# Three of four row normalisations moved from VectorE and ScalarE to Pool in a graph-network layer

### What is the reference?

```python
h   = relu(layernorm(x))                        # per row, eps 1e-5
agg = segment_sum(edge_attr, dst, 50000)        # sum of the edges of each node
h   = concat([h, agg], axis=-1)                 # 50000 x 256
h   = relu(h @ W1 + b1)
h   = relu(h @ W2 + b2)
h   = h @ W3 + b3
out = x + layernorm(h) * gamma + beta           # float32
```

### What was edited?

`ACT_ROWS` goes from 2 to 1, so that ScalarE normalises row 0 alone. `normalise` moves from VectorE's program into Pool's and there handles rows 1 to 3; Pool waits for `rstd1` ahead of `keep_x` of the group after, and normalises behind it, ahead of the next load of x. VectorE's `x_stats` now waits for Pool's `s_hat` before it writes the statistics buffers again.

```diff
-ACT_ROWS = 2
+ACT_ROWS = 1
...
+            def await_normaliser(t):
+                if not there(t):
+                    return
+                pool.wait_ge(s_rstd1, t.g + 1)
+                wait_count(pool, s_xps, t.g - t.depth(PAIR) + 1)
+
+            def normalise(t):
+                if not there(t):
+                    return
+                x_rows_in = x_in[:, t.ring(X_BUFS), :].rearrange("p (r f) -> p r f", r=ROWS)
+                for r in range(ACT_ROWS, ROWS):
+                    last = pool.tensor_scalar(x_hat[:, t.ring(PAIR), r, :], x_rows_in[:, r, :],
+                                              mean_var[:, t.ring(PAIR), r, 0:1], rstd1[:, t.ring(PAIR), r:r + 1],
+                                              ALU.subtract, ALU.mult)
+                last.then_inc(s_hat, 1)
...
             def fast():
                 def turn(at):
                     wait_for_slot(at(LOAD_X_AHEAD))
+                    await_normaliser(at(2))
                     keep_x(at(3))
+                    normalise(at(2))
                     load_x(at(LOAD_X_AHEAD))
...
             def x_stats(t):
                 if not there(t):
                     return
+                wait_count(dve, s_hat, t.g - t.depth(PAIR) + 1)
                 dve.wait_ge(s_x[t.ring(X_BUFS)], (t.round(X_BUFS) + 1) * 16)
...
-            def normalise(t):
-                if not there(t):
-                    return
-                wait_count(dve, s_xps, t.g - t.depth(PAIR) + 1)
-                for r in range(ACT_ROWS, ROWS):
-                    last = dve.tensor_scalar(x_hat[:, t.ring(PAIR), r, :], x_rows_of(t)[:, r, :],
-                                             mean_var[:, t.ring(PAIR), r, 0:1], rstd1[:, t.ring(PAIR), r:r + 1],
-                                             ALU.subtract, ALU.mult)
-                last.then_inc(s_hat, 1)
...
                     low_x(at(1))
                     low_agg(at(1))
-                    normalise(at(2))
```

More of the change, by code:

```diff
@@ L464, in turn @@
                     load_x(t)
+                    await_normaliser(t)
                     keep_x(t)
+                    normalise(t)
                     add_and_store(t)
@@ L825, in turn @@
                     negative_mean(t)
-                    normalise(t)
                     low_x(t)
```

### What did one profiled run look like?

One profiled execution on the slowest core, in us unless ns is written; L12 is line 12 of the kernel. 1 busy time (PEld: TensorE's weight loads), 2 busy tenths in 40 slices (PEclk: granted clock), 3 DMA queues, 4 the chain that ended last, 5 costly groups with the idle time before them and its releaser, 6 DMA issues.

```text
span 576.8 us, 17424 instructions
## 1 busy us (share of the span) xinstructions
PE 547.0 (95%) x3594; PEld 458.8 (80%) x3595; DVE 496.8 (86%) x2008; ACT 493.0 (85%) x1668; POOL 366.9 (64%) x410
## 2 busy tenths in 40 slices
PE   4699999999999999999999999999999999999990
PEld 3268888888888888888888888888888888888770
DVE  4688898899899889889889999989899899988952
ACT  1049999999999999999999999999999999999881
POOL 4566666666676676676666666666666666667431
PEclk9999999999999999999999999999999999999995
DMA  7346666666666666676666666666666666666311
GB/s 228 86 135 199 194 197 201 203 198 204 189 209 198 195 202 191 192 207 184 192 208 190 188 190 200 193 205 195 189 198 196 192 196 194 198 194 206 102 39 51
DMA packets 133575, 105.65 MB, mean 183 GB/s; under 512 B 16385, under 2 KB 120876, under 8 KB 133552
## 3 DMA queue, kind: packets, MB, share of 16 engines
q1 hardware_dynamic: 117696, 53.86, 33.3%
q0 software_dynamic: 15856, 51.53, 27.8%
HBM read 79.73 MB, written 27.20 MB: 185 GB/s over the span
## 4 chain that ended last, share of the span: by engine, by line
PE 91%; DVE 1%; ACT 1%; POOL 1%; issue 1%; DMA 0%; ACTq 0%; POOLq 0%
PE agg_ps L930 30%; PE h_ps L953 15%; PE y_ps L963 15%; PE h_ps L943 8%; PE h_ps L945 8%; PE h_ps L944 8%; PE x_ps L919 7%; POOL dst_win L407 1%; DMA dst_win<-dst_table,block_i 0%; DVE x_hat L745 0%; ACT squares L546 0%; DVE dst_loc L698 0%; POOL result L290 0%; PE h_ps L889 0%; DVE result L790 0%
## 5 line engine op out<-in xcount | busy, mean ns | idle before, releaser
L290 POOL TENSOR_TENSOR result<-result,x_keep 128x512 f32<-128x512 f32 x97 | 122.5, 1263 | 105.9 <-DVE result L790 105.9
L930 PE MATMUL agg_ps<-one_hot,edges 128*128 128x64 f32 x1568 | 186.1, 272 | 0.6 <-DVE one_hot L771 0.6
L930 PEld LDWEIGHTS agg_ps<-one_hot,edges 128*128 128x128 f32 x1568 | 182.8, 192 | 1.2 <-DVE one_hot L771 1.2
L437 POOL TENSOR_TENSOR x_keep<-x_in,beta_all 128x512 f32 (+1 forms) x98 | 129.8, 1325 | 18.5 <-DVE x_hat L745 8.7
L963 PEld LDWEIGHTS y_ps<-w3c,h 128*128 128x128 f32 x784 | 102.8, 191 | 48.1 <-issue 45.9
L790 DVE SCALAR_TENSOR_TENSOR result<-y_ps,rstd,gamma_all 128x128 f32<-128x128 f32 x392 | 110.1, 343 | 2.2
L953 PE MATMUL h_ps<-h,w2s 128*128 128x512 f32 x196 | 105.6, 620 | 0.1
L963 PE MATMUL y_ps<-w3c,h 128*128 128x128 f32 x784 | 103.4, 275 | 1.4 <-ACT y_ps L538 1.4
L546 ACT ACTIVATE squares<-y_ps 128x128 f32<-128x128 f32 x392 | 102.1, 280 | 0.0
L763 DVE TENSOR_TENSOR agg_lo<-agg_ps,agg_hi 128x512 fp32r<-128x512 f32 x98 | 67.8, 691 | 39.5 <-ACT agg_hi L515 39.5
L295 POOL DMA_DIRECT2D out_dram<-result x97 | 54.7, 564 | 61.3 <-POOL result L290 47.1
(11 more groups left out here) (100 smaller groups left out, 753.2 us busy)
## 6 DMA issues: line engine op xcount, KB each, us to landing
edges<-in_edge_attr_dram SPq DMA_DIRECT2D x784, 64.0 KB, 2.2
x_in<-in_x_dram POOLq DMA_DIRECT2D x98, 256.0 KB, 3.4
out_dram<-result POOLq DMA_DIRECT2D x97, 256.0 KB, 2.6
dst_table<-in_dst_dram SPq DMA_DIRECT2D x1, 1552.0 KB
dst_i<-in_dst_dram SPq DMA_DIRECT2D x1, 195.3 KB
out_dram<-result SPq DMA_DIRECT2D x1, 168.0 KB
w<-in_L_gnn_W_dram SPq DMA_DIRECT2D x2, 64.0 KB, 5.6
dst_win<-dst_table,block_i POOLq DMA_INDIRECT x8
```

What stands on the lines that cost most here:

```text
L290: eng.tensor_tensor(r, r, kept(t), ALU.add).then_inc(s_out, 1)
L437: pool.tensor_tensor(kept(t), x_in[:, t.ring(X_BUFS), :].rearrange("p (r f) -> p r f", r=ROWS), beta_all[:, :].unsqueeze(1).to_broadcast([ ...
L930: last = pe.matmul(agg_ps[t.ring(PAIR)][:, w * WIN_NODES:(w + 1) * WIN_NODES], edges[:, t.ring(EDGE_BUFS), w, :], one_hot[:, t.ring(PAIR), ...
```

### How fast was the old version?

| what | value |
| --- | --- |
| median of 3 runs (range) | 581.85 us (578.03 to 582.57) |
| span of the profiled execution | 576.8 us |
| PE busy | 547.0 us (95%) |
| DVE busy | 496.8 us (86%) |
| ACT busy | 493.0 us (85%) |
| POOL busy | 366.9 us (64%) |
| PE's share of the chain that ended last | 91% |
| HBM traffic over the span | 185 GB/s |

### What was predicted before the run?

TensorE was taken to bound the steady part at 5.36 us a turn, with Pool's turn of 4.9 us fitting under it. No gain there plus 3 us at the start: 581.85 + 3 = about 585 us, range 579 to 600.

### What happened to the run time?

New time over old: 1.304, so slower.

| | before | after |
| --- | --- | --- |
| median | 580.11 us (4 runs) | 757.74 us (4 runs) |
| ratio after / before | | 1.304, 95% interval 1.299 to 1.309 |
| span of the profiled execution | 576.8 us | 756.0 us |
| POOL busy | 366.9 us (64%) | 640.2 us (85%) |
| PE busy | 547.0 us (95%) | 612.6 us (81%) |

The change costs 30%. The page of the kernel after: first the busy times, then the chain that ended last (shares of the span by engine, then by line; "issue" is time in which the engine waited for nothing that the profile shows).

What follows compares the result with a forecast made beforehand.

Steps and rivals of the forecast that it cites:

- TensorE bounds the kernel before, so nothing can be gained: Steady part: TensorE busy 100.00 of 100 us, 5.36 us a turn; the removed VectorE and ScalarE operations are off that path.
- A row operation on Pool costs about 0.3 us: Pool's loop turn: each of three moved row operations about 0.3 us, from a 295 ns select and a quarter-add of 316.
- Nothing else makes the operations longer: Pool's loop turn: unstated assumption; the main sum takes three operations at about 0.3 us, with no term for VectorE's accesses.
- the slower case: Pool's loop turn: row operations, also held up by VectorE, cost 0.55 us; about 610 us; chance of slower 0.38.
- Pool's other work is 3.67 us, and 0.3 us until the add's result can be stored: Pool's loop turn: add 1.263, keep 1.290, DMA issues 0.564 and 0.557 us, plus 0.3 us before the store.
- the forecast of 0.9: Pool's loop turn: three moved row operations of about 0.3 us; whole turn 4.9 us, under TensorE's 5.36.
- The start costs 3 us once: Kernel start: first x_hat waits for two keeps and three row operations, 3.6 us later, partly hidden; 3 us counted.
- The strongest way to a slower end: Steady part: at 0.55 us an operation Pool's turn is 5.62 us and bounds; about 610 us; chance of slower 0.38.

### Why the prediction missed

The prediction said 585 us, no change, because Pool would have room for three row operations. The time was 757.74 us, and the main cause is the length of those operations: 2.76 us a turn on Pool, on top of 4.38 us of its other serial work, makes 7.14 us where TensorE needs 5.39. Over 97 turns that is 170.4 of the 179.2 us by which the span grew. The prediction had 0.9 + 3.67 + 0.3 = 4.87 us for Pool's turn. Of the 2.27 us that were missing, 1.45 are the operations' own length, 0.41 their waiting beside VectorE's comparison, and 0.41 Pool's other work.

- **TensorE bounds the kernel before, so nothing can be gained.** This held. TensorE was busy for 100.00 of 100 us. With Pool's row work cut to one 16-column operation, VectorE's comparison replaced by an operation that does not collide with it, and all the new waits across engines kept, the turn was again 5.39 us, no less, although VectorE and ScalarE had been relieved. So the new waits by themselves do not set the pace either.
- **A row operation on Pool costs about 0.3 us.** This is the step that failed. The figure came from an affine select of the same shape (295 ns) and from a quarter of a 128x512 add (316 ns). The operation is a tensor_scalar with two column scalars and two arithmetic steps, and it takes 782 ns undisturbed; on VectorE, before, the same instruction had a median of 340 ns. With 16 columns it still took 417 ns on Pool, with constants in place of the column scalars 632 ns: about 430 ns for the columns (3.3 ns each), 200 fixed, 150 for the column scalars, as far as these few sizes tell. The scaling of the add was not absurd for its own kind: a two-input subtraction over two rows took 301 ns a row. But a tensor_scalar that does no more than subtract one column scalar took 592 ns for one row at its shortest, so it was the wrong kind of operation. The Trainium skill (GPSIMD Engine Reference, section 3.1) gives as a best case 1.8 cycles at 1.2 GHz an element, 1.5 ns, for a tight loop without data-dependent branches; with 128 columns that is an estimate of 0.19 us, to which a dispatch of two software hops comes. This case's runs show 3.3 ns a column for tensor_scalar, so here the measurement decides.
- **Nothing else makes the operations longer.** The sum had no term for it; only the slower case spoke of accesses that hold Pool up. VectorE's one_hot comparison, which reads two SBUF tiles, and Pool's operations kept each other waiting: 0.41 us a turn. With the comparison cut to 4 of 64 nodes the kernel took 718.13 us, 39.6 less. The Trainium skill (SBUF — State Buffer, section "Who interferes with whom") says that a VectorE instruction with two SBUF inputs contends with a GpSimd instruction that reads SBUF, and one with at most one SBUF input outside the two-port modes does not. The traces agree: in the kernel with one 16-column operation a turn on Pool, a one-input operation of about the same length in place of the comparison brought Pool's operation from a mean of 583 to 424 ns and the kernel from 601.57 to 587.26 us.
- **Pool's other work is 3.67 us, and 0.3 us until the add's result can be stored.** Too small by 0.4: the rest of Pool's turn measured 4.38 us, mostly because the gap between add and store is 0.69 us or more in the loop. The row was there before, 61.3 us of idle time over 97 stores (0.63 each); 0.30 us is what the last turns of that trace show, and in the kernel after only the first and last turns, outside the loop, have it. In the 84 turns of the loop Pool's queue runs two register instructions of the store between the two (46 and 29 ns; in one turn the add ended at 410.30 us, they began at 410.3 and 410.4, the store at 411.00), and in the 13 turns outside it runs none; that they are the cause of the longer gap is not shown. So Pool had room for 5.39 - 4.38 = 1.0 us, and the forecast of 0.9 would have just fitted.
- **The start costs 3 us once.** The wait was rightly named, the size was off: layer 1 began 8.7 us later. The three operations took 2.36 us instead of 0.9, and the first transposes came 5.6 us later, not 3.6. The sum had no term for what followed: TensorE, idle for 5.16 us, then worked at half its clock (granted 0.50 between 34 and 44 us), and its steps from there to layer 1 took 8.6 us instead of 5.5. With nearly all of Pool's row work taken out of the steady part and the comparison replaced, this late start (8.9 us there) is what stays in the trace; that kernel's median was 587.26 us, 4.7 us above the 582.57 of before.
- **The strongest way to a slower end** was this very mechanism, with 0.55 us an operation and 610 us. It named the right turn of events with too mild a price; at 0.92 us an operation and 4.38 us of other work the same sum gives 7.14 us.

### What carries over to other kernels?

Before work goes to an engine, its whole serial turn is to be added up, waits on its own results included, and set against the turn of the engine that bounds the kernel; here there was 1.0 us of room where 64% busy looked like 1.9 us (36% of a turn). The price of an operation has to come from a row of the same kind with the same operands: a select of the same size and a quarter of a larger add said 0.3 us where a tensor_scalar with column scalars took 0.78. An engine that work is moved to also meets its neighbour at other moments: here Pool's longer row work met VectorE's two-input comparison for 0.41 us a turn, so operations that hold each other up belong in the sum.

### What did the runs show of the hardware?

- Pool's tensor_scalar in float32 on 128 partitions: 417 ns for 16 columns and 782 for 128 with two column scalars; 632 for 128 and 1493 for 384 with two constants. A two-input subtraction of 256 columns with a broadcast column took 602 ns, about as much as a tensor_scalar that subtracts one column scalar from 128 columns (592 ns at its shortest).
- Pool's operations and a VectorE comparison with two SBUF inputs kept each other waiting: the comparison went from 0.68 us to as much as 2.1 us in the steady part beside Pool's add of 1.3 us, and ended some 0.6 us after it; a Pool row operation went from 782 to as much as 1373 ns.
- How much that costs hangs on how the two programs fall against each other. With one small operation a turn, the same loop ran from 100 to 400 us at 640 to 648 matmuls in 100 us, and from 400 to 500 at 673, with nothing in the program changed between.
- The gap between Pool's add and the store of its result, issued by Pool too, was 0.30 us in the turns outside the loop and 0.69 us in most turns inside it.
